# Moving a batch's routing behind its eighth gate/up group, and the low part of y ahead of the routing's maximum

### Which function is being tuned?

```python
kx = modulated_linear(x, s, k_aff_w, k_aff_b, k_w, k_b)      # 32 batches, 256 x 256
scores = einsum('bnhd,bnjd->bnhj', kx, kx) / sqrt(D)          # 16 heads of 16
out = modulated_linear(softmax(scores) @ kx, s, o_aff_w, o_aff_b, o_w, o_b)   # this is y
...
logits = y @ router_w.T                                       # 16 experts
top_vals, top_idx = top_k(logits, 1)
routed_in = y * sigmoid(top_vals)
routed_out = (up * silu(gate)) @ down_proj                    # of the chosen expert
shared = silu(y @ shared_gate_w.T) * (y @ shared_up_w.T) @ shared_down_w.T
x = x + shared + routed_out
```

### Which lines change?

On TensorE the routing of batch n moves from between the gate/up group 6 and the down group 4 to behind the gate/up group 7, and the down group 5 moves behind the key projection, so that routing and projection follow each other directly. On ScalarE `y_high` is issued ahead of the exponential of the routing's maximum. On VectorE `y_low` is issued ahead of `highest` and `choose`, which find the maximum and the expert.

```diff
                     route_in(n)
                 shared_out(b, 3)
                 shared_in(b, 6)
-                if attend_on and not early:
-                    route_in(n)
                 shared_out(b, 4)
                 shared_in(b, 7)
                 if early:
                     route_rank(b + 1)
                 if listing:
                     first_rows()
-                shared_out(b, 5)
+                if attend_on and not early:
+                    route_in(n)
                 if project_on:
                     project(m + 1)
+                shared_out(b, 5)
                 shared_out(b, 6)
...
                 if attend_on:
+                    y_high(n)
                     score_exp(n)
-                    y_high(n)
...
                 elif attend_on:
+                    y_low(n)
                     highest(n)
                     choose(n)
-                    y_low(n)
```

### What did one profiled run look like?

One profiled execution on the slowest core, in us unless ns is written; L12 is line 12 of the kernel. 1 busy time (PEld: TensorE's weight loads), 2 busy tenths in 40 slices (PEclk: granted clock), 3 DMA queues, 4 the chain that ended last, 5 costly groups with the idle time before them and its releaser, 6 DMA issues.

```text
span 1227.8 us, 49397 instructions
## 1 busy us (share of the span) xinstructions
PE 1134.6 (92%) x19051; PEld 1042.7 (85%) x19052; DVE 866.5 (71%) x2153; ACT 556.2 (45%) x1262; POOL 269.4 (22%) x249
## 2 busy tenths in 40 slices
PE   4699999999999999999999999999997888798786
PEld 3599999999999999999999999999995667676665
DVE  4577777777777777777777777777766656566564
ACT  2444444444444444444444444444335545555453
POOL 0400000000000000000000000000016666666564
PEclk9799999999999999999999999999999898988988
DMA  5012222222222211211222212112133333333331
GB/s 188 15 60 82 69 80 60 60 64 60 60 83 71 81 60 60 64 60 60 85 70 80 60 60 64 60 60 78 56 68 95 111 105 100 111 96 107 101 103 34
DMA packets 80829, 93.33 MB, mean 76 GB/s; under 512 B 21548, under 2 KB 64720, under 8 KB 80788
## 3 DMA queue, kind: packets, MB, share of 16 engines
q1 hardware_dynamic: 68516, 63.63, 17.8%
q0 software_dynamic: 12272, 29.15, 7.9%
HBM read 58.55 MB, written 36.15 MB: 77 GB/s over the span
## 4 chain that ended last, share of the span: by engine, by line
PE 84%; another core or an unknown queue 4%; DVE 3%; ACT 3%; issue 3%; ACTq 1%; DMA 0%; SPq 0%; POOL 0%; DVEq 0%; POOLq 0%
PE bank L567 29%; PE bank L578 15%; PE bank L702 7%; PE bank L482 6%; PE bank L500 5%; PE bank L715 5%; PE bank L522 5%; PE bank L468 5%; PE bank L535 3%; PE bank L514 2%; ACT sb_gu_hi_w L831 1%; PE bank L723 1%; PE bank L690 1%; ACTq L224 1%
## 5 line engine op out<-in xcount | busy, mean ns | idle before, releaser
L567 PE MATMUL bank<-sb_y_hi,sb_gu_hi_w 128*128 128x256 f32 x1024 | 290.7, 284 | 2.6 <-DVE sb_y_lo L1080 1.8
L567 PE MATMUL bank<-sb_y_lo,sb_gu_hi_w 128*128 128x256 f32 x1024 | 288.1, 281 | 0.4 <-issue 0.4
L567 PE MATMUL bank<-sb_y_hi,sb_gu_lo_w 128*128 128x256 f32 x1024 | 287.6, 281 | 0.0
L371 POOL DMA_INDIRECT slot_table<-sb_tokid,sb_slot x64 | 62.2, 971 | 797.6 <-DVE sb_hid L1089 756.3
L825 ACT ACTIVATE sb_hid_hi<-sb_hid 128x256 fp32r<-128x256 f32 x256 | 106.1, 415 | 275.6 <-DVE sb_hid L1089 216.5
L567 PEld LDWEIGHTS bank<-sb_y_hi,sb_gu_hi_w 128*128 128x128 f32 x1024 | 193.0, 189 | 6.2 <-issue 1.6
L567 PEld LDWEIGHTS bank<-sb_y_hi,sb_gu_lo_w 128*128 128x128 f32 x1024 | 192.9, 188 | 0.5 <-issue 0.5
L567 PEld LDWEIGHTS bank<-sb_y_lo,sb_gu_hi_w 128*128 128x128 f32 x1024 | 192.9, 188 | 0.0
L1085 DVE SCALAR_TENSOR_TENSOR sb_silu<-sb_silu,bank 128x256 f32<-128x256 f32 x256 | 106.4, 416 | 111.8 <-ACT sb_silu L819 111.7
L578 PE MATMUL bank<-sb_down_hi,sb_hid_hi 128*128 128x256 f32 x512 | 167.6, 327 | 3.6 <-DVE sb_hid_lo L1095 1.9
L1095 DVE TENSOR_TENSOR sb_hid_lo<-sb_hid,sb_hid_hi 128x256 fp32r<-128x256 f32 x256 | 105.9, 414 | 62.5 <-ACT sb_hid_hi L825 58.8
(11 more groups left out here) (140 smaller groups left out, 2132.5 us busy)
## 6 DMA issues: line engine op xcount, KB each, us to landing
sb_arena<-in_xT SPq DMA_DIRECT2D x32, 256.0 KB, 2.8
routed_rows<-sb_ys SPq DMA_DIRECT2D x32, 256.0 KB, 2.2
y_rows<-sb_ys SPq DMA_DIRECT2D x32, 256.0 KB, 2.4
sb_base<-in_x SPq DMA_DIRECT2D x32, 256.0 KB
sb_e_gu<-in_gate_up SPq DMA_DIRECT2D x32, 256.0 KB
routed_rows<-sb_base SPq DMA_DIRECT2D x32, 256.0 KB, 2.2
sb_e_down<-in_down SPq DMA_DIRECT2D x32, 128.0 KB
sb_arena<-demod_rows SPq DMA_DIRECT2D x31, 128.0 KB
```

What stands on the lines that cost most here:

```text
L567: last = mm(ps_gu[j % 2][:, h * F:(h + 1) * F], w[:, j // JG, k, lo:lo + P], a[:, k, :], start=(k == 0 and n == 0), stop=(k == KT - 1 and ...
```

### How fast was the old version?

| what | before |
|---|---|
| median time of 3 runs | 1231.11 us (1226.68 to 1233.65) |
| the profiled execution's own time | 1229.66 us |
| its span | 1227.8 us |
| PE busy over the span | 1134.6 us (92%) |
| DVE busy over the span | 866.5 us (71%) |
| ACT busy over the span | 556.2 us (45%) |
| one period of the loop (500.95 to 528.17) | 27.22 us, of it PE busy 27.22, DVE 20.79, ACT 12.22 |
| granted TensorE clock in that period | 1.00 |
| routing on PE (L535) in the chain | 0.98 us |
| key projection on PE (L468) in the chain | 1.73 us |
| one down group (L578, 6 matmuls) in the chain | 0.70 to 0.71 us |

### What was expected?

TensorE, busy all 27.22 us of a period, was the bound; 0.11 us wait, 0.1 handover and perhaps 0.1 loop's end, less 0.03 saved, made about 0.25 us a period, 7 us over 28 periods: 1237.5 us, range 1229 to 1245.

### Did it help?

The kernel now needs 2.1% more time.

The changed kernel takes 1257.24 us in the median of 8 runs (1255.69 to 1260.14), the kernel before 1231.24 us in 8 runs on the same chips (1226.68 to 1234.72). The ratio is 1.0214, with a 95% interval of 1.0194 to 1.0233: it is slower by 26 us. The forecast of 1237.5 us had the direction, and its range ended at 1245 us.

What follows compares the result with a forecast made beforehand.

Steps and rivals of the forecast that it cites:

- TensorE is the bound, and no matmul is removed: In the loop, TensorE is busy all 27.22 us of a period; time comes only from less work or new waits.
- One change between the two kinds of fp32 matmul less, worth about 0.03 us a period: On TensorE, one switch between single-pass and full fp32 matmuls goes away, saving about 0.03 us a period.
- VectorE falls 0.76 us behind through the new order: On VectorE, y_low first must wait for y_hi, so the softmax sum starts near 524.42, 0.76 us later.
- Perhaps 0.1 us for the loop's end: At the loop's end, short dependent operations instead of the long y_low cost perhaps 0.1 us a period.
- The slack of 0.65 us at the eighth down group decides: hid_lo ends near 528.28, TensorE's eighth down group wants it at 528.17: slack used up, 0.11 us of wait.
- The forecast's other small terms: Per period: 0.11 us of wait, some 0.1 handover, perhaps 0.1 at the loop's end, less 0.03 saved.
- The rest of the period catches up: Later in the period VectorE has idle time and catches up; no size given.
- The other side, the joined fp32 run saves 0.1 us or more: hid_lo in time, joined run saves 0.1 us a period: near 1228 us; chance 0.08 of over 0.5% faster.

### Why was the prediction too low?

**Main cause.** Some 23 of the 26 us come from putting the low part of y (`y_lo`) ahead of the routing's maximum on VectorE. With that one line moved back and all else of the change kept, the kernel took 1234.14 us against 1257.24 us for the whole change and 1230.76 us for the kernel before. The 3.4 us that stay are for the most part 0.10 us a period, from the maximum, which now waits for the later routing. `y_lo` waits for the high part `y_hi`, VectorE idles 0.61 us in front of it and 0.29 us more at the loop's end, reaches the eighth hidden group 1.05 us late, and TensorE's second gate/up group, which needs the bank that this hidden group frees, waits. It waited 0.86 us a period and lost 0.11 us more in starting again: 0.97 us in a period, over 28 periods (the last of them, without a jump back behind it, lost 0.67 us).

**TensorE is the bound, and no matmul is removed.** Right. A period before held 27.22 us of TensorE's work in 27.22 us, and the granted clock stayed 1.00 after.

**One change between the two kinds of fp32 matmul less, worth about 0.03 us a period.** It is worth still less. With TensorE's new order alone, routing and projection took 0.98 and 1.73 us side by side, as apart, and the whole kernel 1233.93 us, no faster than before. The forecast's 0.03 us had no row behind it: the down group took 0.70 us in both of the places that it compared. From the first matmul of the down group behind the output projection to the next period's first gate/up matmul it was 8.55 us before and 8.54 us with TensorE's new order alone.

**VectorE falls 0.76 us behind through the new order.** Right in kind, and the size came out partly by luck. VectorE reached the softmax sum 1.04 us late, of which 0.30 us are the loop's end, so 0.74 us are left for the order. Within it two errors cancel. `y_lo` started 0.66 us behind the place where the maximum had started, not 0.76, since the handover from `y_hi` took 0.03 us instead of 0.1 and `y_hi` itself began 0.05 us sooner than forecast. And the three pieces of work do not take the same time in any order: the sum starts 0.18 us behind the last short operation, where `y_lo` had started 0.11 us behind it. With ScalarE's and VectorE's new orders alone `y_hi` had to wait longer for the eighth gate/up group: VectorE idled 1.14 us ahead of `y_lo`, and the kernel took 1273.64 us.

**Perhaps 0.1 us for the loop's end.** This term was too small. The gap is 0.29 us at 26 of the 27 jumps back (0.35 us at the first), and where two periods follow each other without a jump it is missing and the period is 0.30 us shorter. Before, the long `y_lo` (0.69 us) stood last and the loop's register work ran behind it; now four short dependent operations of about 0.2 us stand there. The Trainium skill, "Advanced Engine Details and Errata", section Control Flow Timing, puts a compare-and-branch at about 108 ns and an unconditional branch at about 51 ns. By those figures, an estimate, a branch of each kind would be 0.16 us; the 0.29 us measured is more, so a loop's end is better taken from the trace.

**The slack of 0.65 us at the eighth down group decides.** This is the step that failed: the forecast looked for the wait at the wrong consumer. The prediction followed VectorE's queue to the low part of the eighth hidden group and compared that with the down group which reads it. But the hidden group itself, made 1.2 us earlier, has a consumer that comes sooner: the second gate/up group writes the bank that it reads. There the slack was 0.22 us, from 526.33 (end of the hidden group) to 526.59 (first matmul) less 0.04 us of handover. With the lateness of 1.05 us and the 0.11 us of starting again, this deadline gives 0.94 us a period, and 28 periods 26 us. The predicted 0.76 and 0.1 us of lateness against the right slack would have given 0.75 us a period, 21 us, and a forecast of 1252 us.

The slack of 0.65 us was also read too long. The 528.17 in it is from the chain of waits, where a piece begins when the one ahead of it is done; TensorE's timeline before has the down group's first matmul earlier:

```profile
528.01 0.28 PE L578 MATMUL bank<-sb_down_hi,sb_hid_hi 128*128 128x256 f32 x1
```

Against the end of the low part at 527.52 that is 0.49 us. So this deadline too would have been missed by a queue 1.05 us late, had TensorE not already waited at the nearer one. The forecast's other small terms do not change the picture: it added 0.11, 0.1 and 0.1 us and took off 0.03, which is 0.28 and not 0.25 us, and a handover between engines took 0.02 to 0.04 us in the chain after, not 0.1.

**The rest of the period catches up.** Right, but the late stretch has a deadline behind the first. When the eighth hidden group was moved ahead of the softmax sum, and its low part ahead of the turn of the probabilities, the wait at the second gate/up group was gone; about 0.4 us a period stood at the third group instead, and the kernel took 1243.35 us. In the one period of that kernel that ends without a jump back this wait was missing, and the period took 27.22 us, as before.

**The other side, the joined fp32 run saves 0.1 us or more.** It did not come about: with TensorE's order alone the stretch in which the groups were moved got 0.01 us shorter, and the period 0.12 us longer.

### What carries over to other kernels?

A slack is the smallest one over all readers of a late queue, and a reader that only wants the buffer back counts like one that wants the data: go through the operations of the late stretch one by one, and find for each the first instruction that waits for it. On an in-order engine, put the operation that waits for another engine behind those that are ready, unless someone needs its result sooner; `y_lo` was needed by nobody earlier than it had come before. In this kernel a long operation at the end of the loop's body hid the loop's own work, and short dependent ones did not.

### What did the runs show of the hardware?

- A wait of TensorE in the middle of a run of gate/up matmuls costs about 0.11 us more than the wait. In the order where VectorE came just at the limit, the matmul started 0.01 us late and its neighbour 0.22 instead of 0.12 us behind it, and the kernel's period grew by 0.12 us. The Trainium skill, "TensorE: Matmul & The Clock Gate", section Step-by-step: what each phase is for, says that in a stream the drain of one matmul overlaps the fill of the next, while an isolated one cannot hide its drain; the trace agrees with that in kind, with 0.22 and 0.23 us against 0.12 us; what the 0.11 us consist of was not measured. Behind the attention a wait cost nothing more than itself, as the first gate/up matmul there has 0.22 us to its neighbour without a wait too (529.83 to 530.05 before).
- A jump back of VectorE's loop costs 0.30 us when it is not covered by a running operation; the idle time was 0.29 us at 26 of 27 jumps and 0.35 us at the first.
- Inside the loop the two operations of the eighth hidden group start 0.54 us apart (512.29 to 512.83 after), in the period written out behind it 0.44 us (878.56 to 879.00), with the same shapes. The chain has 0.04 us of the queue itself (DVEq) between them inside the loop.
- The part behind the last softmax sum, most of it the routed phase, is not the same from trace to trace: it took 350.0 us before and 346.0 us after, and 345.5 to 349.0 us in the four experiments, with the same code for the routed tiles. This is the main reason why the spans of before and after differ by 24.0 us and their 28 periods by 26.0 us. Its cause stays open.
